# A graph layer's edge stage: four tiles of edges accumulate in one PSUM window of 20 nodes by 8 relations

### What is the reference?

```python
x = x + _L0_gnn_ref(_layernorm(x), L0_gnn_weight, src, dst, edge_type_8, edge_weight)

def _L0_gnn_ref(h, weight, edge_src, edge_dst, edge_rel, edge_norm):
    msg = h[edge_src] * edge_norm[:, None]            # 206250 x 256
    seg = edge_rel * N + edge_dst                     # 8 relations
    agg = segment_sum(msg, seg, num_segments=8 * N)   # per relation and node
    agg = agg.reshape(8, N, 8, 32)
    out = einsum('rnbi,rbio->nbo', agg, weight)       # block-diagonal, summed over relations
    return out.reshape(N, 256)
```

### What was edited?

A quad's four tiles now go into one PSUM window with one base for the quad, 20 nodes wide: TensorE accumulates them (`start` at the first tile, `stop` at the last), and VectorE adds one window of 320 columns a quad (four additions a batch instead of 16). The one-hots of a quad are made by two tensor operations over 4 x 160 columns, an equality and a multiplication by the weights, into a buffer that holds two quads; they are made two quads ahead, the equality before the addition and the multiplication after it. The table of bases has one entry a quad, and the limit that picks the path is 20 nodes a quad instead of 8 a tile.

```diff
+HELD = 2 * QUAD
-NEAR = 8
+NEAR = 20
 CELLS = NEAR * RELS
...
@@ edge_tables
-            st.done(dve.tensor_reduce(wide[:], off_t[:], AX, ALU.max))
...
-            st.done(dve.tensor_scalar(k.base[:], shift[0:1, :], 0.0, float(P), ALU.max, ALU.min))
+            st.done(dve.tensor_scalar(k.base[:], shift[0:1, :].rearrange("p (q u) -> p q u", u=QUAD)[:, :, 0],
+                                      0.0, float(P), ALU.max, ALU.min))
...
-            st.then(dve.scalar_tensor_tensor(far[:], wide[:], float(P // NEAR), far[:], ALU.mult, ALU.max))
-            st.then(dve.scalar_tensor_tensor(far[:], far_q[:], float(QUADS), far[:], ALU.mult, ALU.max))
+            st.then(dve.scalar_tensor_tensor(far[:], far_q[:], float(P) / NEAR, far[:], ALU.mult, ALU.max))
...
+            st.then(dve.scalar_tensor_tensor(off_t[:], within, k.fm[:, 0:1], off_t[:], ALU.mult, ALU.add))
             st.done(dve.scalar_tensor_tensor(k.meta[:, OFF_KIND, :], rel_t[:], apart[:], off_t[:],
                                              ALU.mult, ALU.add))
-            st.then(dve.scalar_tensor_tensor(
-                k.offs[:, :, 0:BT], within.rearrange("p (b t) -> p b t", t=BT), k.fm[:, 0:1],
-                off_t[:].rearrange("p (b t) -> p b t", t=BT), ALU.mult, ALU.add))
+            st.then(dve.tensor_copy(k.offs[:, :, 0:BT], off_t[:].rearrange("p (b t) -> p b t", t=BT)))
@@ gnn0, TensorE
-                for t in range(QUAD):
-                    for h in range(H):
-                        ins = pe.matmul(win[q][:, t, h * CELLS:(h + 1) * CELLS],
-                                        ring[:, m * BT + q * QUAD + t, h * P:(h + 1) * P],
-                                        onehot[:, q * QUAD + t, :], start=True, stop=True)
+                for h in range(H):
+                    for t in range(QUAD):
+                        ins = pe.matmul(win[q][:, h, :], ring[:, m * BT + q * QUAD + t, h * P:(h + 1) * P],
+                                        onehot[:, (q * QUAD + t) % HELD, :], start=(t == 0), stop=(t == QUAD - 1))
@@ gnn0, VectorE
-            def one_hots(b, m, q):
+            def hots_of(m, q):
+                here = onehot[:, q % 2 * QUAD:(q % 2 + 1) * QUAD, :]
+
+                def each(kind):
+                    return scal[m][:, kind, q * QUAD:(q + 1) * QUAD].unsqueeze(2).broadcast_to([P, QUAD, CELLS])
+                return here, each
+
+            def place(b, m, q):
                 if q == 0:
                     dve.wait_ge(staged, b + 1)
-                for t in range(q * QUAD, (q + 1) * QUAD):
-                    ins = dve.tensor_scalar(onehot[:, t, :], k.iota[:, 0:CELLS], scal[m][:, OFF_KIND, t:t + 1],
-                                            scal[m][:, WEIGHT_KIND, t:t + 1], ALU.is_equal, ALU.mult)
-                ins.then_inc(hot, 1)
+                here, each = hots_of(m, q)
+                dve.tensor_tensor(here, k.cell[:].unsqueeze(1).broadcast_to([P, QUAD, CELLS]), each(OFF_KIND),
+                                  ALU.is_equal).then_inc(chain, 1)
+
+            def weight(b, m, q):
+                here, each = hots_of(m, q)
+                dve.wait_ge(chain, QUADS * b + q + 1)
+                dve.tensor_tensor(here, here, each(WEIGHT_KIND), ALU.mult).then_inc(hot, 1)
...
             def add(b, m, q, bases):
-                dve.wait_ge(summed, QUADS * b + q + 1)
                 if q == 0 and not (isinstance(b, int) and b < 4):
                     dve.wait_ge(cleared, b - 3)
-                for u in range(QUAD):
-                    if u:
-                        dve.wait_ge(chain, (QUAD - 1) * (QUADS * b + q) + u)
-                    elif q or not (isinstance(b, int) and b == 0):
-                        dve.wait_ge(added, QUADS * b + q)
-                    here = cells[m][:, :, cols(bases[q * QUAD + u], NEAR)]
-                    dve.tensor_tensor(here, here, win[q][:, u, :].rearrange("p (c n) -> p c n", n=NEAR), ALU.add
-                                      ).then_inc(added if u == QUAD - 1 else chain, 1)
+                if q or not (isinstance(b, int) and b == 0):
+                    dve.wait_ge(added, QUADS * b + q)
+                here = cells[m][:, :, cols(bases[q], NEAR)]
+                dve.tensor_tensor(here, here, win[q].rearrange("p h (r n) -> p (h r) n", n=NEAR), ALU.add
+                                  ).then_inc(added, 1)
...
                     for q in range(QUADS):
                         if q < quads:
+                            dve.wait_ge(summed, QUADS * b + q + 1)
+                            ahead = two_on(b, m, q)
+                            if ahead:
+                                place(*ahead)
                             add(b, m, q, bases)
-                        if not (isinstance(b, int) and b == BATCHES - 1) and q < quads_of(b + 1):
-                            one_hots(b + 1, (m + 1) % 4, q)
+                            if ahead:
+                                weight(*ahead)
```

More of the change, by code:

```diff
@@ L87 @@
 assert LAG + STEP * ROUNDS == BATCHES and LAG + STEP0 * ROUNDS0 == BATCHES
-assert H * CELLS * QUAD == 512
+assert H * CELLS <= 512
 assert BATCHES % 4 == 1
@@ L194, in constants @@
         diff = a.sb("diff", [P, P], I32)
-        column = a.sb("column", [P, P], I32)
+        column = a.sb("column", [P, CELLS], I32)
         made, s = a.sem("iota_made"), a.sem("const_steps")
@@ L203, in _ @@
             pool.iota(diff[:], [[1, P]], base=0, channel_multiplier=-1).then_inc(made, 1)
-            pool.iota(column[:], [[1, P]], base=0, channel_multiplier=0).then_inc(made, 1)
+            pool.iota(column[:], [[1, CELLS]], base=0, channel_multiplier=0).then_inc(made, 1)
         @block.tensor
@@ L215, in _ @@
             st.then(dve.tensor_scalar(k.ident[:], diff[:], 0.0, None, ALU.is_equal))
-            st.then(dve.tensor_copy(k.iota[:], column[:]))
+            st.then(dve.tensor_copy(k.cell[:], column[:]))
             st.then(dve.tensor_reduce(k.head_of[:], k.ident[:].rearrange("p (h t) -> p h t", h=HEADS),
@@ L263, in edge_tables @@
         base_c, base_f = a.sb("base_c", [P, BLOCKS], I32), a.sb("base_f", [P, BLOCKS])
-        far, wide, apart = a.sb("far", [P, 1]), a.sb("wide", [P, 1]), a.sb("apart", [P, 1])
+        far, apart = a.sb("far", [P, 1]), a.sb("apart", [P, 1])
         far_q = a.sb("far_q", [P, 1])
@@ L637, in gnn0 @@
         cells = [v.rearrange("p (c n) -> p c n", n=P + NEAR) for v in flat]
[L638 to L641, removed]
+        rest = k.spare[:, 2 * size:]
+        onehot = rest[:, 0:HELD * CELLS].rearrange("p (t c) -> p t c", t=HELD)
+        carry_hot = rest[:, HELD * CELLS:HELD * CELLS + 2 * P].rearrange("p (m n) -> p m n", m=2)
+        nodes = a.sb("nodes0", [P, 2, D])
+        g_bases = rest[0:1, 0:TPAD].bitcast(I32)
         zero = a.sb("zero0", [P, P + NEAR])
@@ L650, in gnn0 @@
         banks = [a.bank(f"bank0_{i}", BANK) for i in range(6)]
-        win = [banks[q].rearrange("p (t c) -> p t c", t=QUAD) for q in range(QUADS)]
+        win = [banks[q][:, 0:H * CELLS].rearrange("p (h c) -> p h c", h=H) for q in range(QUADS)]
         rows_ps = banks[4][:, 0:D]
@@ L782, in general @@
             def general():
-                act.dma_start(k.base[:], k.base_d.rearrange("(a t) -> a t", a=1)).then_inc(g_based, 16)
+                act.dma_start(g_bases, k.base_d.rearrange("(a t) -> a t", a=1)).then_inc(g_based, 16)
                 for m in range(4):
@@ L897, in _, with two_on @@
             dve.memset(x[:], 0.0).then_inc(x_zeroed, 1)
-            def one_hots(b, m, q):
+            def hots_of(m, q):
[4 more added lines that the diff above has]
+            def place(b, m, q):
                 if q == 0:
                     dve.wait_ge(staged, b + 1)
-                for t in range(q * QUAD, (q + 1) * QUAD):
-                    ins = dve.tensor_scalar(onehot[:, t, :], k.iota[:, 0:CELLS], scal[m][:, OFF_KIND, t:t + 1],
-                                            scal[m][:, WEIGHT_KIND, t:t + 1], ALU.is_equal, ALU.mult)
-                ins.then_inc(hot, 1)
+                here, each = hots_of(m, q)
[5 more added lines that the diff above has]
+                dve.tensor_tensor(here, here, each(WEIGHT_KIND), ALU.mult).then_inc(hot, 1)
+            def two_on(b, m, q):
+                if q + 2 < QUADS:
+                    return (b, m, q + 2) if q + 2 < quads_of(b) else None
+                return None if isinstance(b, int) and b == BATCHES - 1 else (b + 1, (m + 1) % 4, q + 2 - QUADS)
             def carry(b, m):
@@ L950, in period @@
                     _, bases = nc.values_load_multi_w_load_instructions(
-                        k.base[0:1, cols(b * BT, quads * QUAD)], engines=[dve.engine], min_val=0, max_val=P,
+                        k.base[0:1, cols(b * QUADS, quads)], engines=[dve.engine], min_val=0, max_val=P,
                         skip_runtime_bounds_check_because="edge_tables clamps every step to 0..P")
@@ L967, in narrow @@
                 dve.wait_ge(g_ready, 5)
-                for q in range(QUADS):
```

(11 more changed lines are left out.)

### Where does the old version spend its time?

One profiled execution on the slowest core, in us unless ns is written; L12 is line 12 of the kernel. 1 busy time (PEld: TensorE's weight loads), 2 busy tenths in 40 slices (PEclk: granted clock), 3 DMA queues, 4 the chain that ended last, 5 costly groups with the idle time before them and its releaser, 6 DMA issues. The chain is left out here.

```text
span 4682.0 us, 70075 instructions
## 1 busy us (share of the span) xinstructions
PE 3631.7 (78%) x20836; PEld 3156.5 (67%) x20836; DVE 1814.6 (39%) x6710; ACT 1088.2 (23%) x2321; POOL 3180.5 (68%) x3331
## 2 busy tenths in 40 slices
PE   1887787778788777878996277778778778777888
PEld 1887787777777777876885155666656666666666
DVE  6544444444445444445666122222222222222222
ACT  3111111111111111114663022222222222222222
POOL 4777777777777777761222777777777777777771
PEclk7767777777777777778997588888888898888889
DMA  6344444444444444431112544444444444444441
GB/s 188 113 123 120 122 121 119 122 120 123 120 121 119 123 120 122 121 112 59 48 48 82 152 118 126 121 129 121 123 124 124 126 123 126 121 127 121 129 121 38
DMA packets 241549, 542.26 MB, mean 116 GB/s; under 512 B 61676, under 2 KB 108990, under 8 KB 241476
## 3 DMA queue, kind: packets, MB, share of 16 engines
q0 software_dynamic: 155392, 430.52, 33.8%
q10 hardware_dynamic: 50316, 66.06, 4.2%
q1 hardware_dynamic: 35768, 44.79, 3.0%
HBM read 481.66 MB, written 59.48 MB: 116 GB/s over the span
## 5 line engine op out<-in xcount | busy, mean ns | idle before, releaser
L1688 POOL DMA_INDIRECT ring<-table,index x1616 | 1541.6, 954 | 512.7 <-issue 477.2
L696 POOL DMA_INDIRECT ring<-xn,index x1588 | 1506.8, 949 | 488.9 <-issue 474.3
L824 PE MATMUL bank<-spare,ring 128*128 128x64 f32 x6448 | 1042.0, 334 | 412.6 <-DMA ring<-xn,index 380.3
L824 PEld LDWEIGHTS bank<-spare,ring 128*128 128x128 f32 x6448 | 1008.2, 248 | 437.7 <-issue 311.5
L1883 PE MATMUL bank<-ring,acc 128*32 128x264 f32 x3232 | 332.0, 579 | 371.3 <-DMA ring<-table,index 371.3
L1757 ACT ACTIVATE ework<-bank,bn 128x256 f32<-128x256 f32 x800 | 407.8, 560 | 634.8 <-PE bank L1904 452.3
L1883 PEld LDWEIGHTS bank<-ring,acc 128*32 128x32 f32 x3232 | 152.0, 154 | 504.5 <-issue 494.7
L1904 PE MATMUL bank<-acc,wa 128*128 (+1 forms) x1600 | 431.8, 417 | 46.9 <-ACT acc L1748 46.9
L923 DVE TENSOR_TENSOR cells<-cells,bank 128x128 f32 x812 | 234.3, 289 | 543.0 <-PE bank L824 460.3
L2055 DVE TENSOR_TENSOR acc<-iota,off 128x512 f32<-128x512 f32 x102 | 70.8, 694 | 941.9 <-PE bank L1892 930.9
L1904 PEld LDWEIGHTS bank<-acc,wa 128*128 128x128 f32 x1600 | 325.3, 209 | 159.9 <-issue 107.7
(11 more groups left out here) (273 smaller groups left out, 3506.6 us busy)
## 6 DMA issues: line engine op xcount, KB each, us to landing
ring<-table,index POOLq DMA_INDIRECT x1616, 2.8
ring<-xn,index POOLq DMA_INDIRECT x1612, 2.8
sums<-acc ACTq DMA_DIRECT2D x101, 132.0 KB, 2.3
sums<-spare ACTq DMA_DIRECT2D x101, 128.0 KB
acc<-sums ACTq DMA_DIRECT2D x25, 264.0 KB, 3.0
table<-frow SPq DMA_DIRECT2D x24, 264.0 KB, 3.0
nx<-in_x ACTq DMA_DIRECT2D x24, 256.0 KB
nsums<-sums ACTq DMA_DIRECT2D x24, 256.0 KB, 2.9
```

The source lines that it names most:

```text
L696: pool.indirect_dma_start(ring[:, m * BT + t, :], None, k.xn_d, bass.IndirectOffsetOnAxis(ap=index[m][:, t:t + 1], axis=0)).then_inc(got[m ...
L824: ins = pe.matmul(win[q][:, t, h * CELLS:(h + 1) * CELLS], ring[:, m * BT + q * QUAD + t, h * P:(h + 1) * P], onehot[:, q * QUAD + t, :], ...
L1688: pool.indirect_dma_start(ring[:, par * BT + t, :], None, k.table1_d, bass.IndirectOffsetOnAxis(ap=index[par][:, t:t + 1], axis=0)).then_i ...
```

### How long did it take before?

| | before |
|---|---|
| time, median of 3 runs | 4685.02 us |
| the profiled execution's own time | 4683.83 us |
| its span in the profile | 4682.0 us |
| TensorE matmul busy, share of the span | 3631.7 us, 78% |
| GpSimd busy | 3180.5 us, 68% |
| VectorE busy | 1814.6 us, 39% |
| ScalarE busy | 1088.2 us, 23% |
| gathers of the first edge stage, from first to last start | 101.0 to 2090.4 us |
| mean granted TensorE clock | 0.804 |

### What did the forecast say?

GpSimd's gathers were taken to bound the changed stage at 20.03 us a batch, unaltered by the change; only the 2 us saved ahead of the first gather counted: 4685 minus 2 gives 4683 us, range 4675 to 4692.

### Faster or slower?

Run time went up by 1.5%.

| | before | after |
|---|---|---|
| time, median | 4685.19 us (6 runs, 4683.57 to 4688.95) | 4752.61 us (6 runs, 4745.76 to 4761.85) |
| ratio | | 1.0147, 95% interval 1.0133 to 1.016 |
| span of the profiled execution | 4682.0 us | 4746.9 us |
| gathers of the first edge stage, first to last start | 101.0 to 2090.4 us | 102.5 to 2156.1 us |
| from the last gather's start to the end | 2591.6 us | 2590.8 us |

The kernel got slower by 1.5%. The two profiled spans differ by 64.9 us: 1.5 us arise ahead of the stage's first gather, 64.2 us between its first and last gather, and 0.8 us come back behind it. TensorE and VectorE are busy for less time than before; GpSimd, which the diff doesn't touch, is busy for 65.3 us more.

A forecast was written before the change was run, and what follows sets the result against it.

The forecast's parts named there:

- GpSimd sets the pace of the stage, by its gathers: Changed stage, 800 to 1600 us: 639 gathers, 1.252 us each, 20.03 us a batch, hardly any idle time waiting for TensorE.
- The change touches neither the gathers nor their number, so the stage keeps its 1.252 us a gather: Changed stage: only an engine needing over 20.03 us a batch, or work before the first or after the last gather, shows.
- VectorE is off the path, with slightly less work: Changed stage, per quad: four 289 ns additions become one of 0.5 us; four 330 ns one-hots become two of about 0.7 us.
- TensorE's matmuls get 1.25 times dearer, and fit into the slack: Changed stage, 160 columns instead of 64: quads go from 10.3 to 12.9 us a batch, inside 4.0 us of slack.
- the strongest way to end slower: TensorE's matmul grows linearly from 64 columns: quads 1.53 times, plus 5.5 us a batch, about 4835 us; any slower result 0.11.
- Ahead of the first gather 1 to 2 us are saved: Before the stage's first gather VectorE drops a reduction and three quarters of a 1664-column operation, gains a copy: 1 to 2 us less.
- At the end of the stage shorter additions and longer matmuls cancel: Behind the last gather of the changed stage: a shorter VectorE addition and longer TensorE matmuls cancel, no net time.
- The clock's reserve: TensorE, mean granted clock 0.71: lone quad 3.65 us, two back to back 3.68 us; a busier engine should run faster more often.

### Why was the prediction wrong?

It said 4683 us, within 0.2% of before; measured were 4752.61 us, 1.47% slower. Step by step:

- **GpSimd sets the pace of the stage, by its gathers.** Right, before and after: hardly any of its idle time waits for another engine, and TensorE waits for gathered rows.
- **The change touches neither the gathers nor their number, so the stage keeps its 1.252 us a gather.** This step failed, and it is the main cause. A gather's time is not its own: if it starts while VectorE runs an operation that reads two operands from SBUF, it lasts longer by the rest of that operation less 0.13 us. The change replaced four one-hot operations a quad with one SBUF tensor each (330 ns) by two with two SBUF inputs (0.82 us each). In the profiled executions the time of the stage's gathers beyond 946 ns rose from 5.9 to 70.1 us, by 64.2 us, and the time from the first to the last of them rose by 64.2 us as well; the whole spans differ by 64.9 us. With one operand of each operation moved to PSUM, and lengths, columns and order of the large operations kept, the kernel took 4690.20 us beside 4693.84 us for the kernel before on the same chip (ratio 0.9993, interval 0.9983 to 1.0002), and none of the 298 gathers that started inside those operations was held.
- **VectorE is off the path, with slightly less work.** The work did fall (1765.4 us busy instead of 1814.6; the addition takes 0.48 us, estimated at 0.5, the two operations 0.82 us each and not 0.7). The conclusion was wrong: by its waits VectorE was off the path, but it lengthened the gathers that are on it.
- **TensorE's matmuls get 1.25 times dearer, and fit into the slack.** It fits, and the size was too high: the records went from 333 to 340 ns and the quads of a batch from 10.3 to 11.4 us, not to 12.9. But the mean granted clock from 800 to 1600 us rose from 0.71 to 0.90 as well, so what 160 columns cost at an equal clock stays open. Nor was the strongest way to end slower, a matmul that grows linearly, the one that came. With the one-hots made by tile again and all the rest of the change in place the kernel took 1.0005 times the time of before (interval 0.9996 to 1.0015): accumulation, wider windows and four additions a batch together neither cost nor give anything measurable.
- **Ahead of the first gather 1 to 2 us are saved.** The sign was wrong: the stage's first gather starts 1.5 us later (102.5 us against 101.0). In the three other kernels with the changed preparation it starts at 101.2, 102.8 and 103.0 us, and in the other one with the old preparation at 100.9. VectorE did finish earlier there, its last operation ending at 88.2 us instead of 91.0, but the last of the 24 early gathers ends at 97.0 us instead of 95.6. GpSimd sets the end of that block too: its 24 gathers took 30.9 us instead of 28.8, and so the block ended later although it began 0.65 us earlier (59.1 us against 59.8). There as well gathers are held by long operations with two SBUF inputs, as the timeline of the kernel after shows (L530 and L531 each read two SBUF tensors of 1664 columns; the pause of 5.5 us between that block's last gather and the stage's first is the same in both kernels):

```profile
83.28 1.95 DVE L530 SCALAR_TENSOR_TENSOR off_t<-ring,fm,off_t 128x1664 f32<-128x1664 f32 x1
83.43 2.62 POOL L334 DMA_INDIRECT ring<-xn,index  x1 [0.30 <-issue]
85.26 1.95 DVE L531 SCALAR_TENSOR_TENSOR meta<-rel_t,apart,off_t 128x1664 f32<-128x1664 f32 x1
86.35 1.92 POOL L334 DMA_INDIRECT ring<-xn,index  x1 [0.31 <-issue]
```

- **At the end of the stage shorter additions and longer matmuls cancel.** Not contradicted, and not shown either: from the last gather's start to the end it is 2591.6 us before and 2590.8 after, but that stretch takes in the second graph layer, and in the four other kernels that were run it lies between 2586.8 and 2595.0 us.

The kernel before already had the sign of it in its trace: from 381 us on ten of the stage's gathers last 1.13 to 1.35 us, most of them 160 us apart. Each starts inside the operation of VectorE's normalisation that adds two SBUF tensors for 0.68 us, which runs every 80 us. The first of them:

```profile
381.41 0.68 DVE L934 TENSOR_TENSOR nx<-nx,nsums 128x512 f32<-128x512 f32 x1
381.56 1.35 POOL L696 DMA_INDIRECT ring<-xn,index  x1 [0.30 <-issue]
```

The prediction took the mean of 949 ns for the gather's own cost and did not ask what made the long ones.

### What carries over to other kernels?

Where GpSimd's indirect gathers set the pace, look at every VectorE operation that runs beside them and count its SBUF inputs: with two, nearly each gather that starts inside it is late by the rest of the operation, less 0.13 us. Fewer, longer operations can then lose although VectorE works less. A form with one tensor input, or one operand in PSUM, avoided the loss here (1.0005 and 0.9993 times the time of before). Cutting each of the two operations into four avoided only part of it (1.0086 instead of 1.0147 times). An engine whose idle time says that it is off the path isn't free to be given any kind of work: compare the durations, not only the waits, of the engine that is on it.

### What did the runs show of the hardware that was not expected?

- **The hold reaches the end of the operation that runs.** Extra time = end of the operation minus the gather's start minus 0.13 us, to 4 ns in the median for operations of 0.82 us, 3 ns for those of 0.42 us and 6 ns for those of 0.32 us. It mostly ends there even when the next one of the same kind follows at once. The exceptions are ten gathers of the kernel with the two operations cut into eight: the operation behind took over and held them up to 0.95 us.
- **Which of the two is first is decided within some 0.03 us, and the other one pays.** In the kernel after, gathers that started up to 29 ns after an operation with two SBUF inputs were not held; the operation took up to 883 ns instead of 820. Those that started 36 ns or more after it were held.

```profile
827.71 0.88 DVE L909 TENSOR_TENSOR spare<-cell,scal 128x640 f32<-128x640 f32 x1 [4.96 <-PE bank L824]
827.74 0.95 POOL L696 DMA_INDIRECT ring<-xn,index  x1 [0.30 <-issue]
```

The Trainium skill, on the page "SBUF — State Buffer", section "Who interferes with whom", says that whoever issues first has the shared ports for the whole instruction and that the other one is blocked. For VectorE ahead of the gather the trace agrees. For the gather ahead of VectorE it does not: in the kernel after such an operation was 63 ns longer at most, beside a gather of 946 ns.

- **An fp32 tensor_scalar between SBUF tensors holds a gather only from about 0.1 us after its own start.** Of the gathers that started well inside one, 36 of 143 were held in the kernel before (64 columns) and 64 of 245 at 160 columns. None of them had started sooner than 106 ns (64 columns) and 125 ns (160 columns) after the operation; 89 and 155 gathers had, and none of these was held.
- **A gather holds a tensor_scalar too.** In the kernel before, 253 of the 1612 one-hot operations started 0.3 to 0.75 us into a gather and were over 30 ns longer than the median, up to 568 ns instead of 309. At least nine in ten of them ended as if they had begun 0.65 us after the gather's start. The equalities and multiplications of the kernel after that started 0.4 to 0.6 us into a gather kept their length, 817 to 827 ns. The minimum, median and maximum over the stage, before:

```profile
L903 DVE TENSOR_SCALAR spare<-iota,scal x1612: 300/309/568, 113.6 to 2080.9; 128x64 f32<-128x64 f32 x180
```

- **TensorE was granted a higher clock in the kernels with more columns a matmul.** From 800 to 1600 us the granted clock was 0.71 before and with the one-hots alone changed (matmuls of 64 columns), and 0.90 or 0.91 in all four kernels with matmuls of 160 columns. Both are means between the two levels of 1.2 and 2.4 GHz. A quad that stands alone took 3.65 us before, at a granted clock of 0.50 (the lower level), and 2.41 us after, at 1.00 (the higher one), with 2.5 times the columns; some quads of after took 4.09 us, one of them at 0.59. Busy time and granted clock of the engines in that stretch, before and after:

```profile
800.00:1600.00 800.00, 638.44 (x3943) 620.82 (x3942) 387.15 (x1519) 111.65 (x240) 605.63 (x639) 0.71 0.42 121
```

```profile
800.00:1600.00 800.00, 598.83 (x3852) 569.16 (x3851) 358.92 (x707) 115.47 (x235) 610.76 (x622) 0.90 0.41 118
```

The first number after the stretch is TensorE's busy time, 638.44 and 598.83 us: it fell while the columns rose. The clock's reserve was there as the prediction had supposed. That a busier engine gets it is not shown, as TensorE's busy time was the smaller one at the higher clock, and nothing in the time hangs on it, since TensorE waits for the gathers in both.
